# A gate layer whose context product covers even times only, with a third weight, and layer-norm squares summed by ScalarE

### What is the reference?

```python
x = x + (x @ W_subj[id].T + b_subj[id])          # y below
ctx = causal_ema(y, tau_ctx)                     # ctx[t] = alpha * ctx[t-1] + y[t], along time
wg = sigmoid(concat([y, ctx]) @ Wg.T + bg)
gated = y * wg
h1 = gelu(y @ Wn1.T + bn1)
mod = 0.5 + sigmoid(h1 @ Wn2.T + bn2)            # D = 2 columns
traces = [causal_ema(gated * mod[..., d:d+1], tau[d]) for d in range(2)]
temporal = sum_d traces[d] * softmax(blend)[d]
out = (gelu(y @ Wsoma.T + bsoma) * sigmoid(temporal @ Wtemp.T + btemp)) @ Wout.T
y = y + layernorm(out) * gamma + beta
```

### What does the change do?

The recurrence gives the context at an odd time from the one before: ctx[2s+1] = alpha * ctx[2s] + y[2s+1]. The gate layer's context product is therefore taken at even times alone (256 columns). Even times add the product of y with y's weight; odd times add alpha times the context's product and the product of y with a third weight, the sum of y's weight and the context's. `ys` is read with a stride of two elements. ScalarE copies the context's product out of PSUM (`keep`), VectorE adds (`add_ctx`), and Tanh follows on the sum. The third weight is formed while tile 0 starts. In the layer norm, ScalarE sums each row tile's squares and VectorE multiplies by gamma, without a mean of its own. The kept context shrinks to its even times, and some buffers share memory to make room.

```diff
+        wboth = sb("wboth", [P, KT, 2, E], F32R)
...
+        ctx_even = cts[:, 0:2].rearrange("p a h n -> p (a h n)").rearrange("p (c h n) -> p c h n", c=KT, h=2)
...
+            def ctx_product(n, o):
                 for i, k in enumerate(CTX_ORDER):
                     if o == 0:
                         need(pe, ctx_lo, n * KT + i + 1)
-                    m = split_mm(psA[:, o], cols(wg, KT + k, o), pair(cts, k), False, i == KT - 1)
+                    m = split_mm(ctx_bank(n, o)[:, :HALF], cols(wg, KT + k, o), pair(ctx_even, k), i == 0, i == KT - 1)
+                m.then_inc(q_mm, 1)
+
+            def even_product(n, o):
+                for k in range(KT):
+                    split_mm(gate_bank(n, o)[:, :HALF], cols(wg, k, o), [ys[:, k, h, EVEN] for h in (HI, LO)],
+                             k == 0, k == KT - 1)
+
+            def odd_product(n, o):
+                for k in range(KT):
+                    m = split_mm(gate_bank(n, o)[:, HALF:], cols(wboth, k, o), [ys[:, k, h, ODD] for h in (HI, LO)],
+                                 k == 0, k == KT - 1)
                 m.then_inc(g_mm, 1)
 
             def gate_layer(n):
                 for o in range(KT):
-                    need(pe, ln_centred, (n - 1) * KT + o + 1)
-                    gate_of_y(o)
-                    gate_of_ctx(n, o)
+                    if o == 1:
+                        need(pe, mod_sum, n + 1)
+                    if o >= 2:
+                        need(pe, q_kept, n * KT + o - 1)
+                    ctx_product(n, o)
+                    need(pe, ln_scaled, (n - 1) * KT + o + 1)
+                    even_product(n, o)
+                    odd_product(n, o)
...
                 weights(AT_G + KT)
-                gate_of_y(0)
-                gate_of_y(1)
+                even_product(0, 0)
+                even_product(0, 1)
                 weights(AT_G + 2 * KT)
-                gate_of_ctx(0, 0)
-                gate_of_ctx(0, 1)
+                pe.wait_ge(soma_done, 1)
+                ctx_product(0, 0)
+                pe.wait_ge(soma_done, 2)
+                ctx_product(0, 1)
+                pe.wait_ge(both_lo, KT)
+                odd_product(0, 0)
+                odd_product(0, 1)
+                pe.wait_ge(q_kept, 1)
+                ctx_product(0, 2)
                 pe.wait_ge(mod_sum, 1)
-                gate_of_y(2)
-                gate_of_ctx(0, 2)
+                even_product(0, 2)
+                odd_product(0, 2)
+                pe.wait_ge(q_kept, 2)
+                ctx_product(0, 3)
                 pe.wait_ge(h1_hi, 1)
-                gate_of_y(3)
-                gate_of_ctx(0, 3)
+                even_product(0, 3)
+                odd_product(0, 3)
...
+            def split_both(k):
+
+                buf, _, _ = staged(AT_G + KT + k)
+                act.wait_ge(both_sum, k + 1)
+                act.activation(wboth[:, k, HI], buf, ACT.Copy).then_inc(both_hi, 1)
+
+            def keep(n, o):
+
+                need(act, q_mm, n * KT + o + 1)
+                product = ctx_bank(n, o)[:, :HALF]
+                if o < 2:
+                    need(act, sg_lo, n * KT)
+                    act.activation(th[:, o, EVEN], product, ACT.Copy)
+                    act.activation(th[:, o, ODD], product, ACT.Identity, scale=decay[:, 0:1]).then_inc(q_kept, 1)
+                else:
+                    need(act, g_sum, n * KT)
+                    act.activation(kept[:, o - 2], product, ACT.Copy).then_inc(q_kept, 1)
+
+            def gate(n, o):
+                need(act, g_sum, n * KT + o + 1)
+                act.activation(th[:, o % 2], th[:, o % 2], ACT.Tanh, bias=half_b[:, V_BG + o:V_BG + o + 1], scale=0.5)\
+                   .then_inc(g_th, 1)
...
+            def sum_squares(n, rows=KT):
+
+                need(act, sg_raw, n * KT + KT)
+                for j in range(rows):
+                    need(act, ln_rstd, n * KT)
+                    need(act, o_mm, n * KT + j + 1)
+                    act.activation(soma[:, j], psA[:, j], ACT.Square, scale=E ** -0.5, accum_out=mean_sq[:, j:j + 1])\
+                       .then_inc(ln_squared, 1)
+
...
             def gates(n, late_x=None):
-                need(act, sg_lo, n * KT)
-                for o in range(KT):
-                    need(act, g_mm, n * KT + o + 1)
-                    if o >= 2:
-                        need(act, blended, n * KT + o - 1)
-                    act.activation(th[:, o % 2], psA[:, o], ACT.Tanh, bias=half_b[:, V_BG + o:V_BG + o + 1], scale=0.5)\
-                       .then_inc(g_th, 1)
-                    if o >= 1:
-                        split_blend(n, o - 1)
-                    if o == 1 and late_x is not None:
-                        split_x(late_x)
+                gate(n, 0)
+                keep(n, 2)
+                gate(n, 1)
+                keep(n, 3)
+                split_blend(n, 0)
+                if late_x is not None:
+                    split_x(late_x)
+                gate(n, 2)
+                split_blend(n, 1)
+                gate(n, 3)
+                split_blend(n, 2)
                 split_blend(n, KT - 1)
...
+            def add_weights(k):
+
+                of_y, _, _ = staged(AT_G + k)
+                of_ctx, _, _ = staged(AT_G + KT + k)
+                dve.wait_ge(w_hi, AT_G + KT + k + 1)
+                dve.tensor_tensor(of_ctx, of_ctx, of_y, ALU.add).then_inc(both_sum, 1)
+
+            def low_both(k):
+                buf, _, _ = staged(AT_G + KT + k)
+                dve.wait_ge(both_hi, k + 1)
+                minus(wboth[:, k, LO], buf, wboth[:, k, HI]).then_inc(both_lo, 1)
+
+            def add_ctx(n, o):
+
+                need(dve, g_mm, n * KT + o + 1)
+                need(dve, q_kept, n * KT + o + 1)
+                bank = gate_bank(n, o)
+                if o < 2:
+                    times = th[:, o].rearrange("p (s two) -> p two s", two=2)
+                    dve.tensor_tensor(times, bank.rearrange("p (two s) -> p two s", two=2), times, ALU.add).then_inc(g_sum, 1)
+                else:
+                    need(dve, blended, n * KT + o - 1)
+                    dve.tensor_tensor(th[:, o % 2, EVEN], bank[:, :HALF], kept[:, o - 2], ALU.add)
+                    stt(th[:, o % 2, ODD], kept[:, o - 2], decay[:, 0:1], bank[:, HALF:], ALU.mult, ALU.add)\
+                        .then_inc(g_sum, 1)
+
...
+                add_ctx(n, 0)
...
+                    if c + 1 < KT:
+                        add_ctx(n, c + 1)
...
-                def stats_of(j):
-                    need(dve, o_mm, n * KT + j + 1)
-                    dve.bn_stats(stats[:, j], psA[:, j]).then_inc(ln_stats, 1)
-
-                def aggregate(j):
-
-                    dve.bn_aggr(mv[:, j], stats[:, j]).then_inc(ln_mv, 1)
-
-                def centre(j):
-                    need(dve, ln_mv, n * KT + j + 1)
-                    stt(normed[:, j % 2], psA[:, j], mv[:, j, 0:1], gamma_b[:], ALU.subtract, ALU.mult)\
-                        .then_inc(ln_centred, 1)
+                def scale(j):
+                    need(dve, ln_squared, n * KT + j + 1)
+                    if j >= 2:
+                        need(dve, result, n * KT + j - 1)
+                    dve.tensor_tensor(normed[:, j % 2], psA[:, j], gamma_b[:], ALU.mult).then_inc(ln_scaled, 1)
...
-                stats_of(0)
-                for j in range(1, KT):
-                    if j == 2 and not first:
-                        modulation(n + 1)
-                    need(dve, ln_stats, n * KT + j)
-                    stats_of(j)
-                    aggregate(j - 1)
-                    if j >= 3:
-                        need(dve, result, n * KT + j - 2)
-                    centre(j - 1)
-                    if j == 2:
-                        finish(0)
-                need(dve, ln_stats, n * KT + KT)
+                scale(0)
+                scale(1)
+                finish(0)
+                if not first:
+                    modulation(n + 1)
+                scale(2)
                 finish(1)
-                aggregate(KT - 1)
-                need(dve, result, n * KT + 2)
-                centre(KT - 1)
+                scale(3)
                 finish(2)
```

More of the change, by code:

```diff
@@ L48 @@
 QUADS = 4
+HALF = N // 2
+EVEN, ODD = slice(0, N, 2), slice(1, N, 2)
 QP = P // QUADS
@@ L85, in build @@
         ys = sb("ys", [P, KT, 2, N], F32R)
-        cts = sb("cts", [P, KT + 2, 2, N], F32R)
-        h1s = sb("h1s", [P, 2, N], F32R)
+        cts = sb("cts", [P, KT, 2, N], F32R)
+        ctx_even = cts[:, 0:2].rearrange("p a h n -> p (a h n)").rearrange("p (c h n) -> p c h n", c=KT, h=2)
+        h1s = cts[:, 2]
         xraw = sb("xraw", [P, KT, N])
@@ L95, in build @@
         tr1 = sb("tr1", [P, N])
-        h1 = sb("h1", [P, N])
-        mod_row = sb("mod_row", [D, N])
+        h1 = tr1
+        mod = sb("mod", [P, D, N])
+        mod_row = mod[0:D, 0]
         mod_low = h1[0:D]
-        mod = sb("mod", [P, D, N])
```

(159 more changed lines are left out.)

10 lines of the change are left out of this document (5 added, 5 removed).

### Where does the old version spend its time?

One profiled execution on the slowest core, in us unless ns is written; L12 is line 12 of the kernel. 1 busy time (PEld: TensorE's weight loads), 2 busy tenths in 40 slices (PEclk: granted clock), 3 DMA queues, 4 the chain that ended last, 5 costly groups with the idle time before them and its releaser, 6 DMA issues.

```text
span 558.4 us, 7059 instructions
## 1 busy us (share of the span) xinstructions
PE 553.0 (99%) x2450; PEld 458.3 (82%) x2450; DVE 489.2 (88%) x746; ACT 227.2 (41%) x383; POOL 76.8 (14%) x101
## 2 busy tenths in 40 slices
PE   9999999999999999999999999999999999999996
PEld 7888888888888888888888888888888888888885
DVE  6799999898998979899897996979969799699976
ACT  6886544213533135341444115441163421623251
POOL 0000023100240004200052000520005100051002
PEclk9999999999999999999999999999999999999999
DMA  7843120413013400243002240021400311005102
GB/s 239 277 135 87 38 76 0 138 27 102 0 40 113 113 0 0 75 150 98 16 1 90 62 113 1 1 113 38 113 0 0 114 38 39 0 1 151 39 0 75
DMA packets 32634, 37.86 MB, mean 68 GB/s; under 512 B 2770, under 2 KB 19666, under 8 KB 32610
## 3 DMA queue, kind: packets, MB, share of 16 engines
q1 hardware_dynamic: 32178, 37.14, 22.1%
q10 hardware_dynamic: 432, 0.41, 0.2%
HBM read 20.73 MB, written 8.42 MB: 52 GB/s over the span
## 4 chain that ended last, share of the span: by engine, by line
PE 99%; POOLq 0%; ACT 0%; DVE 0%; DVEq 0%; issue 0%; POOL 0%
PE psA L324 15%; PE psA L323 15%; PE psA L325 15%; PE psB L325 12%; PE psB L323 12%; PE psB L324 12%; PE psA L500 5%; PE psA L499 5%; PE psA L503 5%; PE psA L587 1%; PE psB L347 1%; PE psB L348 0%; PE psA L531 0%; PE psB L351 0%; PE psA L528 0%; PE psA L527 0%
## 5 line engine op out<-in xcount | busy, mean ns | idle before, releaser
L913 POOL TENSOR_TENSOR res<-res,beta_b 128x512 f32<-128x512 f32 x28 | 51.3, 1863 | 384.7 <-DVE xs_sgs L956 384.7
L1098 DVE TENSOR_TENSOR_SCAN tr<-decay,tr_last,tr 128x512 f32<-128x512 f32 x64 | 78.5, 1269 | 0.0
L712 ACT ACTIVATE cts<-tr 128x512 fp32r<-128x512 f32 x32 | 20.3, 633 | 97.0 <-DVE tr L1105 96.8
L956 DVE TENSOR_TENSOR cts<-tr,cts 128x512 fp32r<-128x512 f32 x64 | 50.5, 792 | 5.6 <-ACT cts L712 5.6
L1034 DVE TENSOR_TENSOR_SCAN tr<-decay,ctx_last,y 128x512 f32<-128x512 f32 x32 | 53.4, 1709 | 0.0
L737 ACT ACTIVATE th<-psA,half_b 128x512 f32<-128x512 f32 x24 | 16.5, 689 | 80.3 <-PE psA L325 80.3
L953 DVE SCALAR_TENSOR_TENSOR tr<-th,blend,mod 128x512 f32<-128x512 f32 x64 | 45.3, 749 | 1.1
L325 PE MATMUL psB<-xs_sgs,wl 128*128 128x512 f32 x116 | 45.1, 389 | 0.0
L323 PE MATMUL psB<-xs_sgs,wl 128*128 128x512 f32 x116 | 45.1, 389 | 0.0
L324 PE MATMUL psB<-xs_sgs,wl 128*128 128x512 f32 x116 | 45.1, 389 | 0.0
L323 PE MATMUL psB<-ys,wsoma 128*128 128x512 f32 x112 | 43.6, 389 | 0.0
(11 more groups left out here) (211 smaller groups left out, 1263.7 us busy)
## 6 DMA issues: line engine op xcount, KB each, us to landing
res<-normed SPq DMA_DIRECT2D x64, 128.0 KB, 2.7
out<-res SPq DMA_DIRECT2D x31, 256.0 KB, 2.0
xraw<-in_x_t SPq DMA_DIRECT2D x7, 1024.0 KB, 5.4
mod<-mod_rows SPq DMA_DIRECT2D x8, 512.0 KB, 3.4
res<-in_w_g SPq DMA_DIRECT2D x4, 256.0 KB, 4.7
res<-in_w_temp SPq DMA_DIRECT2D x4, 256.0 KB, 3.6
xraw<-in_w_out SPq DMA_DIRECT2D x4, 256.0 KB, 3.6
xraw<-in_w_subj SPq DMA_DIRECT2D x1, 1024.0 KB, 5.3
```

Source lines behind the costliest of these rows:

```text
L712: act.activation(cts[:, tr_slot(c), HI], tr0[:, c % 2], ACT.Copy).then_inc(bl_hi, 1)
L913: pool.tensor_tensor(res[:, j], res[:, j], beta_b[:], ALU.add).then_inc(res_beta, 1)
L956: return dve.tensor_tensor(dst, a, bits(hi), ALU.subtract)
L1098: dve.tensor_tensor_scan(buf, decay[:, 1 + d:2 + d].to_broadcast([P, N]), buf, tr_last[:, d, c:c + 1], ALU.mult, ALU.add).then_inc(trace, 1)
```

### How fast was the old version?

| what | before |
|---|---|
| time, median of 3 runs | 560.99 us (560.98 to 561.09) |
| profiled execution: its own time, and its span | 560.62 us, 558.4 us |
| TensorE matmul busy | 553.0 us (99%), 2450 matmuls |
| TensorE weight loads busy | 458.3 us (82%) |
| VectorE busy | 489.2 us (88%), 746 instructions |
| ScalarE busy | 227.2 us (41%), 383 instructions |
| GpSimd busy | 76.8 us (14%) |
| granted TensorE clock, mean | 0.999 |

### What was predicted before the run?

TensorE was taken to bound the kernel before, with VectorE's chain becoming the limit after the change. The sum was 561 + 7 (first tile) - 6.6 (six middle tiles) + 2 (last tile), about 563 us, range 551 to 574 us.

### Faster or slower?

The kernel now needs 11.0% more time.

The changed kernel takes 621.97 us (621.48 to 624.0, four runs) against 561.04 us for the kernel before in the same session: 1.1096 times as long, 95% interval 1.1082 to 1.1111. It is slower by 61 us.

What follows compares the result with a forecast made beforehand.

Steps and rivals of the forecast that it cites:

- the first term: Gate layer: 144 matmuls at 0.12 us replace 96 at 0.226, 17.3 against 21.7 us per tile, if strided reading costs nothing.
- half rate: Gate layer: if reading every second element ran at half rate, the kernel would land near 605 us, outside the range.
- the first tile: VectorE is full there; eight third-weight passes, about 0.6 us each, and the additions put its output layer some 7 us later.
- the six middle tiles: Each gains about 1.1 us, not 4.4, because VectorE's chain limits the saving; 6.6 us in the sum.
- the last tile: Loses about 2 us on VectorE's chain from the gate to the output layer.
- VectorE's chain as the next limit: Gate to output layer: about 3.3 us more per tile; output layer's first operand 45.2 us after the gate layer begins.
- The norm: Statistics leaving VectorE save it 3.5 us per tile, but in a stretch where it waits for the next tile's input anyway.

### Why was the prediction wrong?

**The main cause.** The change halves the columns of the gate layer's matmuls but lets two thirds of them read every second element, and a matmul that reads so takes 0.227 us for 256 columns, the price of 512 neighbours. The gate layer went from 21.76 to 27.49 us per tile, which is 40.1 of the 61 us in the seven tiles behind the first. Another 15.0 us are tile 0, where VectorE's chain came later (with neighbouring columns it was 16.4 us there), and 5.8 us are smaller losses in the other tiles. With the same matmuls reading neighbours, all else unchanged, they fell to 0.12 us and the kernel from 622 to 582.3 us; with that pattern alone put into the kernel before, it took 648 us instead of 560.5.

**The step that failed** is the first term: 144 x 0.12 = 17.3 us for the gate layer, "if reading every second element costs nothing". The price came from rows of neighbouring columns. The prediction named half rate as the other case and worked it out at 605 us, but left it outside a range of 551 to 574 us without a row to exclude it. An operand pattern that no row shows should have widened the range or been given a chance of its own. That case was right in its term (8 x 5.8 = 46 us) and 17 us short in the sum: 561 + 46 is 607, so the 605 us hold nothing for the first tile or for smaller losses. Slower did get the larger chance, 0.53, but the forecast behind it was 2 us, from the first tile; the pattern had no part in it.

This was not the only term that was off. With neighbouring columns, that is with the first term as assumed, the kernel took 582.3 us, which also lies above the range: tile 0 lost 16.4 us where 7 were forecast, the six middle tiles lost 2.0 together where a gain of 6.6 was forecast, and the last tile lost 3.9, not 2.

The Trainium skill, page "Advanced Engine Details and Errata", section "SBUF Cachelines", asks for at least two hits on a cacheline to absorb the access latency; its page "SBUF — State Buffer", section "Specifications (TRN2)", gives the line as 16 bytes. If two hits were enough, every second 4-byte element, two to a line, would cost nothing. No run here agrees: 0.227 against 0.12 us, and with every fourth element read, one to a line, 256 columns took hardly more, 0.233 us. The measurement decides.

**VectorE's chain as the next limit** was right as a mechanism, though the slow gate layer hid it. The prediction put the output layer's first operand 45.2 us into the tile and the gain at 1.1 us a tile, not 4.4. With neighbouring columns the output layer began 44.65 us into tile 2, behind a wait of 2.5 us, and two of the six middle tiles took 67.0 against 68.45 us, 1.45 us less. The other four gained next to nothing or lost. What was missed is what the wait brings: after it the granted clock was 0.58 in tile 2, the output layer took 1.6 us more, and the tile's gain was gone; this happened behind four of five such waits. Tile 3 also waited 4.0 us for its input's low part, which no term held.

**The first tile** was mis-sized: its output layer was to come some 7 us later and came 15.0 us later, and 16.4 us later with neighbouring columns. In the changed kernel VectorE's chain there began 8.6 us later (first gated product at 50.28 instead of 41.72 us). Ahead of it, the input's low part already started 5.4 us later (42.28 instead of 36.90), behind the eight passes for the third weight, which the prediction counted. Another 1.6 us are a wait for the modulation's rows, and the rest is the new addition with its hand-over to ScalarE. Then VectorE stood 2.8 us, since ScalarE's queue held a blend's high part behind 6 us of output weights. About 3.4 us more came with the other three additions and their hand-overs, so that the fourth blend's low half came 14.7 us later (84.05 instead of 69.31).

What the prediction left out is what queues behind the third weight. The weight buffers stay occupied until it is formed, so the DMA queue issues the first temporal weights at 36.6 us instead of 22.2 us, and the modulation's rows behind them at 42.5 instead of 34.6 us; VectorE waits for those. The stand behind the output weights was left out too; taking that blend forward alone gave back 1.4 us, not clear of the noise. These shares are read from the traces; no run left out the third weight.

**The norm** was called without effect, since VectorE waits for the input anyway in that stretch. Nearly right: that part alone, put into the kernel before, made it 1.8 us slower, through one wait in tile 0, and the 26 us of VectorE that it freed bought nothing.

**The last tile** was put at 2 us of loss; it adds about 6.0 us in the changed kernel, which is the gate layer's 5.8 us and little else, and 3.9 us with neighbouring columns.

### What carries over to other kernels?

Price a matmul by rows with the same reading pattern, not the same number of columns alone: here, halving the columns by a step of two bought nothing (0.227 us either way), and the layout in which the wanted columns are neighbours, as the even context is stored, made the product cheaper (0.12 us). Before TensorE's work is cut, find the chain that ends last once it is shorter: with neighbouring columns, waiting for VectorE's chain took back 3 of the 4.5 us that TensorE saved in a tile, and behind most of these waits the lower clock took the rest. An extra weight formed while the kernel starts also holds its staging buffers longer, and all that queues behind them: the first tile came 15.0 us later, not 7.

### What did the runs show of the hardware?

- Matmuls with the granted clock at 1.00: 256 neighbouring columns every 0.12 us, 512 every 0.227 us; every second element 0.227 and 0.45 us; two of every four, 256 columns, 0.228 us; every fourth element, 256 columns, 0.233 us.
- At a granted clock of 0.50, 256 columns of every second element still came every 0.23 us (a stretch of 3.2 us in tile 0 of the changed kernel), while 256 neighbouring ones came every 0.21 us (2.7 us in tile 0 of the kernel with neighbouring columns) instead of 0.12. The price of the strided reading did not follow TensorE's clock. What sets it is not settled here.
- In the kernel with neighbouring columns the granted clock behind equal waits of 2.5 us differed: 0.58 in the 3.3 us behind the one in tile 2, 1.00 behind the one in tile 4, both after long stretches of TensorE without a gap. In tile 0 of the changed kernel a wait of 2.58 us left it at 1.00, and one of 2.06 us was followed by 0.58. At the lower of its two levels (1.2 GHz) a matmul of 512 columns took 0.43 us. Why one wait lowers the clock and the other doesn't is not settled here.
